# Scaling attention probabilities on GpSimd, with new engine orders

## The edit

The product that scales the probabilities goes from VectorE (four instructions a group, one a head) to GpSimd (one instruction a group, with the inverse sums broadcast along the row). VectorE makes all four copies of P^T, ScalarE none. The minima that feed the exponentials are taken by group, not by half. All engines get a new `step`; the projection is of batch n-2 in `step(n)`, not n-3, and a batch's first products with the values come one step earlier. `step` now serves batches n = 4 to 14 alone: what comes before and after is written out call by call, among it the transposes of the normalised tokens, the biases and the null value, which stood ahead of or between the first steps.

```diff
-            def maxima(m, half):
+            def maxima(m, g):
...
-                hs = slice(8 * half, 8 * half + 8)
-                dve.wait_ge(e_s[2 * half], m + 1)
-                dve.wait_ge(e_s[2 * half + 1], m + 1)
+                hs = slice(HG * g, HG * g + HG)
+                dve.wait_ge(e_s[g], m + 1)
                 dve.wait_ge(e_nl, 2 * m + 2)
-                v.tensor_tensor(nm[:, m % 2, hs], mx[:, hs], nnl[:, m % 2, hs], ALU.min).then_inc(e_nm[half], 1)
+                v.tensor_tensor(nm[:, m % 2, hs], mx[:, hs], nnl[:, m % 2, hs], ALU.min).then_inc(e_nm[g], 1)
...
 # exponentials, on ScalarE
-                act.wait_ge(e_nm[g // 2], m + 1)
+                act.wait_ge(e_nm[g], m + 1)
...
 # VectorE
-            def normalised_probs(m, g):
-                dve.wait_ge(e_rd[g], m + 1)
-                for i in range(HG):
-                    last = v.tensor_scalar(pr[:, g, i, :], pr[:, g, i, :], rden[:, m % 2, HG * g + i:HG * g + i + 1], None,
-                                           ALU.mult)
-                last.then_inc(e_pn[g], 1)
...
 # GpSimd
+            def normalised_probs(m, g):
+                pool.wait_ge(e_rd[g], m + 1)
+                by_head = rden[:, m % 2, HG * g:HG * g + HG].rearrange("p (i o) -> p i o", o=1).to_broadcast([128, HG, T])
+                g_.tensor_tensor(pr[:, g], pr[:, g], by_head, ALU.mult).then_inc(e_pn[g], 1)
...
 # TensorE
             def step(n):
+                queries(n, 1)
                 queries(n, 0)
-                probs_T(n - 2, 2)
-                values(n - 2, 0)
+                probs_T(n - 2, 3)
                 scores(n - 1, 1)
-                probs_T(n - 2, 3)
+                values(n - 2, 1)
                 keys_values(n)
-                queries(n, 1)
-                values(n - 2, 1)
-                project(n - 3)
+                null_weights_T(n - 2)
                 probs_T(n - 1, 0)
+                project(n - 2)
                 queries_T(n, 0)
-                null_weights_T(n - 2)
                 keys_T(n)
                 queries_T(n, 1)
+                probs_T(n - 1, 1)
                 scores(n, 0)
-                probs_T(n - 1, 1)
+                values(n - 1, 0)
+                probs_T(n - 1, 2)
...
-            for n in range(2, B + 3):
-                step(n)
+            normalised_T(0)
+            biases(0)
+            queries(0, 1)
+            queries(0, 0)
+            keys_values(0)
+            biases(1)
+            null_value()
+            biases(2)
+            biases(3)
...
+            for n in range(4, 15):
+                step(n)
...
+            values(B - 2, 1)
+            probs_T(B - 1, 0)
+            null_weights_T(B - 2)
+            project(B - 2)
+            probs_T(B - 1, 1)
+            probs_T(B - 1, 2)
+            values(B - 1, 0)
+            probs_T(B - 1, 3)
+            values(B - 1, 1)
+            null_weights_T(B - 1)
+            project(B - 1)
...
 # ScalarE
             def step(n):
-                squared_queries(n, 0)
+                output(n - 3)
                 exps(n - 1, 0)
-                outputs_T(n - 2, 0)
+                squared_queries(n, 1)
                 null_probs(n - 1, 0)
                 exps(n - 1, 1)
-                squared_queries(n, 1)
+                squared_queries(n, 0)
+                outputs_T(n - 2, 1)
                 keys_values(n)
-                outputs_T(n - 2, 1)
-                null_probs(n - 1, 1)
+                null_weights_T(n - 2)
                 norm_seeds(n)
                 exps(n - 1, 2)
                 unit_keys(n)
                 queries_T(n, 0)
                 keys_T(n)
-                null_weights_T(n - 2)
-                output_seed(n - 3)
+                null_probs(n - 1, 1)
+                output_seed(n - 2)
                 exps(n - 1, 3)
-                probs_T(n - 1, 1)
                 queries_T(n, 1)
-                output(n - 3)
+                outputs_T(n - 1, 0)
...
 # VectorE
             def step(n):
+                maxima(n - 1, 0)
                 probs_T(n - 2, 2)
-                query_norms(n, 0)
-                normalised_probs(n - 2, 3)
-                biased_scores(n - 1, 3)
+                biased_scores(n - 1, 1)
+                maxima(n - 1, 1)
                 probs_T(n - 2, 3)
                 sums(n - 1, 0)
+                query_norms(n, 1)
+                inverse_sums(n - 1, 0)
                 biased_scores(n - 1, 2)
-                query_norms(n, 1)
-                maxima(n - 1, 1)
+                sums(n - 1, 1)
+                query_norms(n, 0)
+                maxima(n - 1, 2)
                 key_norm(n)
...
 # GpSimd
             def step(n):
-                output_scale(n - 3)
+                normalised_probs(n - 2, 3)
                 output(n - 3)
-                null_shifts(n, 0)
-                null_weights(n - 1)
-                null_shifts(n, 1)
+                null_shifts(n - 1, 0)
+                null_weights(n - 2)
+                normalised_probs(n - 1, 0)
+                normalised_probs(n - 1, 1)
+                null_shifts(n - 1, 1)
                 output_variance(n - 2)
+                normalised_probs(n - 1, 2)
+                output_scale(n - 2)
```

More of the change, by code:

```diff
@@ L197, in build @@
         e_s, e_dn, e_rd, e_pn = each("e_s", HGS), each("e_dn", HGS), each("e_rd", HGS), each("e_pn", HGS)
[L198 removed]
+        e_nm, e_sq, e_qh = each("e_nm", HGS), each("e_sq", 2), each("e_qh", 2)
         e_kn, e_ss, e_nq, e_nl, e_st, e_var, e_no, e_mr = (sem(n) for n in (
@@ L426, in scores @@
                     pe.wait_ge(e_s[3], m)
+                else:
+                    pe.wait_ge(one["a_bias"], 3)
+                    pe.wait_ge(one["g_mask"], 2)
+                    pe.wait_ge(one["v_onesb"], 1)
                 for r in range(2):
@@ L462, in values @@
                 else:
-                    pe.wait_ge(one["a_xnT"], NG)
+                    pe.wait_ge(one["a_bias"], HGS)
                 for w in range(0, HG * T, 256):
@@ L484, in keys_values @@
                     pe.wait_ge(c_kT, m)
+                else:
+                    pe.wait_ge(one["v_wkvn"], 1)
                 mm(MB[:, 0:NH + 2 * D], xT[:, m * T:(m + 1) * T], wkvn[:], start=True, stop=True).then_inc(t_kv, 1)
@@ L518, in project @@
                 else:
+                    pe.wait_ge(one["a_xnT"], NG)
                     pe.wait_ge(one["v_nvw"], 1)
@@ L576, in _ @@
             biases(3)
[L577 to L583, removed]
-            for n in range(2, B + 3):
-                step(n)
+            normalised_T(1)
+            queries_T(0, 0)
+            keys_T(0)
+            queries_T(0, 1)
+            normalised_T(2)
+            scores(0, 0)
+            queries(1, 1)
@@ new lines, in _ @@
+            keys_values(1)
+            queries(1, 0)
+            scores(0, 1)
+            normalised_T(3)
+            probs_T(0, 0)
+            probs_T(0, 1)
+            values(0, 0)
+            keys_T(1)
+            queries_T(1, 0)
+            probs_T(0, 2)
+            queries_T(1, 1)
+            scores(1, 0)
+            queries(2, 1)
+            queries(2, 0)
+            keys_values(2)
+            probs_T(0, 3)
+            scores(1, 1)
+            values(0, 1)
+            null_weights_T(0)
@@ new lines, in _ @@
+            probs_T(1, 0)
+            project(0)
+            probs_T(1, 1)
+            keys_T(2)
+            queries_T(2, 0)
+            queries_T(2, 1)
+            keys_values(3)
+            scores(2, 0)
+            queries(3, 1)
+            probs_T(1, 2)
+            values(1, 0)
+            queries(3, 0)
+            probs_T(1, 3)
+            scores(2, 1)
+            values(1, 1)
+            null_weights_T(1)
+            probs_T(2, 0)
+            project(1)
+            probs_T(2, 1)
@@ new lines, in _ @@
+            values(2, 0)
+            keys_T(3)
+            queries_T(3, 0)
+            queries_T(3, 1)
+            scores(3, 0)
+            probs_T(2, 2)
+            for n in range(4, 15):
+                step(n)
+            queries(B - 1, 1)
+            queries(B - 1, 0)
+            probs_T(B - 3, 3)
+            scores(B - 2, 1)
+            values(B - 3, 1)
+            keys_values(B - 1)
+            null_weights_T(B - 3)
+            probs_T(B - 2, 0)
+            project(B - 3)
@@ new lines, in _ @@
+            queries_T(B - 1, 0)
+            keys_T(B - 1)
+            queries_T(B - 1, 1)
+            probs_T(B - 2, 1)
+            scores(B - 1, 0)
+            values(B - 2, 0)
+            probs_T(B - 2, 2)
+            probs_T(B - 2, 3)
+            scores(B - 1, 1)
+            values(B - 2, 1)
[6 more added lines that the diff above has]
+            probs_T(B - 1, 3)
@@ L709, in squared_queries @@
                     act.wait_ge(e_sq[half], m)
+                else:
+                    act.wait_ge(one["v_wkvn"], 1)
                 fn(q2[:, 8 * half:8 * half + 8].rearrange("p h d -> p (h d)"), bq[:, half, :],
```

(350 more changed lines are left out.)

52 lines of the change are left out of this document (27 added, 25 removed).

## The program it belongs to

```python
x = x + moe(x, cond_64, ...)
xn = ln(x, g_norm)
q = (xn @ Wq).reshape(b, n, 16, 64).transpose(0, 2, 1, 3)
k, v = split(xn @ Wkv)                      # one head, with a null key and value in front
sim = 8 * einsum('bhid,bjd->bhij', l2norm(q) * q_scale, l2norm(k) * k_scale) + bias
attn = softmax(where(mask & causal, sim, neg))
out = einsum('bhij,bjd->bhid', attn, v).reshape(b, n, 1024)
x = x + ln(out @ Wout, g_out)
```

## Baseline

| | before |
|---|---|
| time, median of 3 runs | 352.27 us (351.33 to 353.36) |
| time of the profiled execution | 353.98 us |
| its span | 352.2 us |
| TensorE busy | 309.6 us (88%) |
| VectorE busy | 289.3 us (82%) |
| ScalarE busy | 224.6 us (64%) |
| GpSimd busy | 58.4 us (17%) |

### One profiled run, no edit

How to read it: one execution, slowest core, us unless ns; L and a number is a source line. 1 busy time by engine, 2 the same in 40 slices (tenths; PEclk the granted TensorE clock), 3 DMA queues, 4 the chain that set the end, 5 groups by cost and what they waited for, 6 DMA issues and landing times. The chain is left out here.

```text
span 352.2 us, 7571 instructions
## 1 busy us (share of the span) xinstructions
PE 309.6 (88%) x2013; PEld 201.3 (57%) x2013; DVE 289.3 (82%) x1382; ACT 224.6 (64%) x861; POOL 58.4 (17%) x191
## 2 busy tenths in 40 slices
PE   5887999999958779999999999999999999997662
PEld 4743545555635546656656666566566566565352
DVE  2697678879746899999999999999999999998600
ACT  2333132221544688889898898898898988988410
POOL 0040302021200000022021121120221211211222
PEclk9996999999978698999999999999999999999885
DMA  6824000000000000000000000000000000000000
GB/s 169 232 61 111 13 0 0 2 0 2 2 0 0 0 3 1 3 7 4 10 8 3 8 9 2 9 1 10 8 2 12 7 3 8 10 0 11 7 6 9
DMA packets 12545, 6.64 MB, mean 19 GB/s; under 512 B 3494, under 2 KB 12222, under 8 KB 12504
## 3 DMA queue, kind: packets, MB, share of 16 engines
q1 hardware_dynamic: 12504, 6.17, 6.5%
HBM read 5.10 MB, written 1.06 MB: 18 GB/s over the span
## 5 line engine op out<-in xcount | busy, mean ns | idle before, releaser
L682 ACT ACTIVATE pr<-ssb,nm 128x128 f32<-128x128 f32 x256 | 98.9, 389 | 1.9 <-DVE nm L1075 0.6
L1063 DVE CUSTOM_DVE_ANT_0 ssb<-bk,bias 128x128 f32<-128x128 f32 x256 | 57.4, 282 | 6.8 <-PE bk L434 6.7
L1101 DVE TENSOR_SCALAR pr<-pr,rden 128x128 f32<-128x128 f32 x256 | 55.5, 279 | 0.6
L448 PE MATMUL bk<-const,pr 128*128 128x128 f32 x256 | 42.9, 291 | 14.4 <-DVE pr L1101 11.5
L682 ACT ACTIVATION_READ_ACCUMULATOR pr<-ssb,nm 128x1 f32 x256 | 48.3, 189 | 0.0
L448 PEld LDWEIGHTS bk<-const,pr 128*128 128x128 f32 x256 | 27.7, 143 | 33.2 <-DVE pr L1101 19.4
L434 PE MATMUL bk<-kT,qT 64*128 64x128 f32 x512 | 38.7, 292 | 0.0
L638 ACT ACTIVATE gs<-bk 128x512 f32<-128x512 f32 x20 | 11.9, 594 | 40.4 <-PE bk L336 40.3
L466 PE MATMUL bk<-pT,kvs 128*64 128x256 f32 x256 | 35.6, 399 | 2.1 <-DVE pT L1111 2.0
L521 PE MATMUL bk<-wo,oT 128*128 128x128 f32 x256 | 34.5, 291 | 3.2 <-ACT olin L787 3.2
L434 PEld LDWEIGHTS bk<-kT,qT 64*128 64x128 f32 x512 | 32.4, 194 | 7.7 <-issue 7.7
(11 more groups left out here) (206 smaller groups left out, 525.0 us busy)
## 6 DMA issues: line engine op xcount, KB each, us to landing
xa<-in_x SPq DMA_DIRECT2D x4, 256.0 KB, 5.0
biasr<-relbias_scratch SPq DMA_DIRECT2D x4, 256.0 KB, 4.1
out<-ores SPq DMA_DIRECT2D x16, 64.0 KB, 1.6
wq<-in_L_cond_Wq SPq DMA_DIRECT2D x1, 512.0 KB, 3.9
wo<-in_L_cond_Wout SPq DMA_DIRECT2D x1, 512.0 KB, 4.9
rows<-in_p_rows SPq DMA_DIRECT2D x1, 304.0 KB, 6.6
wg<-in_L_cond_w_gate SPq DMA_DIRECT2D x1, 256.0 KB
wu<-in_L_cond_w_up SPq DMA_DIRECT2D x1, 256.0 KB
```

The costliest lines, as they stand in the source:

```text
L448: last = tr(PTB[:, i * T:(i + 1) * T], pr[:, g, i, :], ident)
L682: last = fn(pr[:, g, i, :], ssb[:, g, i, :], ACT.Exp, scale=-1.0, bias=nm[:, m % 2, h:h + 1], accum_out=rsum[:, m % 2, h:h + 1])
L1063: last = v.tensor_tensor_reduce(ssb[:, g, i, :], SB[g % 2][:, i * T:(i + 1) * T], bias[:, h, :], 1.0, 3e38, ALU.add, ALU.min, mx[:, h:h + 1])
L1101: last = v.tensor_scalar(pr[:, g, i, :], pr[:, g, i, :], rden[:, m % 2, HG * g + i:HG * g + i + 1], None, ALU.mult)
```

## Expected

VectorE was taken to bound the attention stage before the change and TensorE after it. Gains of 13 us from the batches, 4 from the start and 7 from the end sum to 24 us, giving 328 us, range 317 to 341.

## Measured

Run time went down by 3.1%.

| | before | after |
|---|---|---|
| time, median | 351.86 us, 4 runs (351.33 to 353.36) | 341.84 us, 4 runs (339.65 to 342.98) |
| ratio, with its 95% interval | | 0.969 (0.965 to 0.973) |
| time of the profiled execution | 353.98 us | 339.65 us |
| its span | 352.2 us | 337.9 us |
| TensorE, VectorE, ScalarE, GpSimd busy | 309.6, 289.3, 224.6, 58.4 us | 300.1, 267.6, 216.4, 123.4 us |

The change gains 10.0 us. The two profiled executions stand 14.3 us apart: that of before was above its median, and that of after is the fastest of its four.

The account below looks back on a forecast made before the run.

Parts of the forecast that it names:

- a shorter batch: Attention stage: TensorE becomes the bound, a batch falls from 13.9 to 13.1 us, 13 us over 16 batches.
- an earlier start: Before the first exponential at 111.1 us: minima by group and an earlier first projection bring it some 4 us forward.
- a shorter end: After the last exponential: with the earlier output projection moved ahead, about 16 us pass in place of 23, 7 us less.
- the forecast 13.1: Steady attention batch: TensorE's work gives 13.2 us by its busy share, expected 13.1 as its ends hide short waits.
- The rival kept for a slower kernel: Attention stage: GpSimd's product takes twice its 1.04 us, TensorE waits 0.5 us more a group, about 365 us; chance of slower 0.05.
- What the move freed: Attention batch: scaling products leave VectorE, which falls to about 11.4 us; ScalarE loses a copy and ends at about 11.6.

## Review

### Why the prediction was right in direction and wrong in size

It forecast 328 us (317 to 341) by a sum of 24 us: 13 from a shorter batch, 4 from an earlier start, 7 from a shorter end. The kernel took 341.84 us, 10.0 us less than before, and the profiled executions differ by 14.3 us.

- **Main cause.** Between the profiled executions the whole gain lies at the two ends. The first exponential starts at 101.6 us in place of 111.1, and 16.0 us pass after the last one starts in place of 23.4: 16.9 us. Of these, 3.3 us arose in the stage of the experts, where the granted clock from 28 to 37 us was 1.00 in the one execution and 0.62 in the other; two variants of the changed kernel, with this stage untouched, had 0.62 again, so the 3.3 us can't be put down to the change. That leaves 13.6 us for the new orders of the two ends. The 16 batches between them take 2.6 us more (220.3 us in place of 217.7), where 13 us less had been forecast. That term of the sum is the step that failed.
- **The steady batch: what failed.** The prediction held that with VectorE unloaded TensorE would set the pace at 13.1 us, read from its busy share of 38 in 40. The distance of two batches fell only from 13.82 to 13.72 us. TensorE was not full: with half of its query products left out, 0.8 us a batch, the distance stayed at 13.70 us. A closed chain set it, through scores, bias, minimum, exponentials, the copy of the values' result, projection, query transposes and scores again.
- **What held that chain.** The change put a stall into it. GpSimd's product of the last group started 0.08 us ahead of VectorE's next first minimum, and the minimum took 0.98 us in place of 0.15, to the product's end. With the product made to wait for that minimum, and nothing else changed, the minimum took 0.16 us, the distance 13.25 us and the kernel 335.74 us, 6.1 us less. So 0.47 of the 0.62 us a batch by which 13.72 us missed the forecast 13.1 lay there. The Trainium skill, "SBUF — State Buffer", section "Who interferes with whom", says that a VectorE instruction with two inputs in SBUF contends with a GpSimd instruction that reads SBUF, and that the order of issue decides which of the two is blocked. The trace agrees: the product started first, and the minimum took 0.98 us beside it and 0.15 us without it.
- **The rival kept for a slower kernel** had the contention the other way round: the product was to stretch to twice its 1.04 us. It took 1.04 us on average all through the steady stretch, and it was VectorE that waited. Its price doesn't come out of its own numbers either: 0.5 us for each of 64 groups on top of 328 us makes 360, not 365.
- **13.2 us was not TensorE's floor either.** With the wait the distance was 13.25 us, which looks like the floor that was forecast; with the wait and the shorter query products it was 13.16 us, in one run. Another chain closes there, and by subtraction it keeps back 0.36 of the 0.83 us of the stall: the next batch's exponentials stand on ScalarE behind its copy of the values' result, which stands behind the scores on TensorE.
- **What the move freed was sized well.** VectorE was put at 11.4 us a batch. It was busy for 125.57 of 140 us, 12.3 us a batch, and 11.5 without the 0.83 us stall. ScalarE, put at 11.6, had 11.7 us, and GpSimd, put at 7.1, had 6.9. With the product back on VectorE under the new orders the kernel took 374.6 us, at 15.71 us a batch, 33 us more than with the move: these orders need the move, and what it freed was not spent on a shorter batch.
- **Left out: the first batches.** Batches 1 to 3 follow one another after 17.2, 15.4 and 15.6 us, where before it had been 14.1, 14.0 and 13.9: 6.2 us lost, of which the prediction knew nothing. Part of it is TensorE's clock: waiting for GpSimd's first product and for the copies of the first transposes, TensorE was busy for 1.23 of 4 us from 104 to 108 us, and from 108 to 112 us the granted clock was 0.50, its lower level of 1.2 GHz. With idle products in those holes it stayed at 1.00, batch 1 followed after 14.9 us and the kernel took 338.42 us, 3.4 us less by the medians, though the intervals of the two kernels' ratios to before overlap. In two other kernels with the same beginning the clock from 106 to 118 us was 0.86 in place of 0.72, and batch 1 followed after 16.0 and 16.1 us. A later place for the first product with the values didn't help (342.97 us). What holds batches 2 and 3 stays open.
- **The ends: right, the start undersized.** The end was put at 7 us and gave 7.4 us: the projection of the batch before the last now runs ahead of the last transposes, and the last projection no longer waits 3.22 us for ScalarE to read it. The start was put at 4 us and gave 6.2 us, once the 3.3 us of the experts' stage are taken off its 9.5: TensorE's first query product follows the experts after 1.2 us in place of 4.7. No run put the old orders of the ends back, so what each reordering is worth is read from the traces and not tested.

### What to carry to other kernels

A busy share of 95% on the next engine is not a floor on the time: follow the chain through one period, and see whether it comes back to the same instruction on one engine or goes round several. When a large elementwise instruction moves to GpSimd, look for the short VectorE instructions with two SBUF inputs that will start beside it: here one that stood on the chain took nearly the whole length of the product (0.98 of 1.04 us), and a wait that keeps the two apart made the kernel faster. The beginning of this kernel paid twice for holes on TensorE, once for the hole and once for the slower clock behind it. And before a difference of two profiled executions is put down to a change, look at a stage that the change leaves alone: here 3.3 of 14.3 us had arisen there.

### What the runs showed of the hardware that had not been expected

- A stalled VectorE instruction counts as busy. The minimum's 0.98 us stand in VectorE's busy time, so 0.83 us of its 12.3 us a batch were waiting.
- The stall takes short instructions of several kinds: in each steady batch one addition of sums took 0.40 us beside a product (0.16 elsewhere), and beside products of GpSimd at the beginning the key's sum of squares took 1.02 us (0.22 elsewhere), and the scaling of 17 norms, which has one input, 0.97 us (0.18 elsewhere). P^T copies and the scaling of queries, which read PSUM, took the 0.68 us that they took elsewhere.
- The clock fell in the holes of one batch's handovers: 0.98 from 104 to 108 us, 0.50 from 108 to 112 us, and 1.00 in both stretches once TensorE was busy for 3.52 and 3.59 us of each 4.
